# Attention heads that share the projected keys and values in a macaron block

**Profiler page.** The page is one execution under the profiler, slowest core; times in us unless marked ns, Lnnn a source line. Parts: engine busy times, 40 slices in busy tenths (PEclk is TensorE's granted clock), DMA queues, the critical chain, the costliest instruction groups (busy, mean ns, idle before and its releaser), DMA issues.

```text
span 1022.4 us, 28246 instructions
## 1 busy us (share of the span) xinstructions
PE 845.6 (83%) x9985; PEld 589.7 (58%) x9985; DVE 828.7 (81%) x1523; ACT 641.9 (63%) x1232; POOL 634.7 (62%) x626
## 2 busy tenths in 40 slices
PE   1199963799999999999999999999999988269970
PEld 1188951256556556555655555555565687269970
DVE  6756585699999999999999999999999866625562
ACT  2276742677777777777777677678777753147640
POOL 4840625378778778777877767777786822470614
PEclk9999986899999999999999999999999998569995
DMA  9843211000000000000000000000000000043222
GB/s 255 217 125 88 74 46 26 0 2 2 2 0 1 0 0 0 0 0 1 1 2 1 0 0 0 0 0 0 0 0 1 2 2 2 29 120 102 72 71 56
DMA packets 50771, 33.15 MB, mean 32 GB/s; under 512 B 5096, under 2 KB 48256, under 8 KB 50704
## 3 DMA queue, kind: packets, MB, share of 16 engines
q1 hardware_dynamic: 46608, 23.83, 8.7%
q0 software_dynamic: 4096, 8.40, 2.9%
HBM read 17.79 MB, written 14.42 MB: 32 GB/s over the span
## 4 chain that ended last, share of the span: by engine, by line
PE 62%; DVE 14%; issue 7%; POOL 7%; ACT 6%; DMA 2%; ACTq 0%; POOLq 0%; DVEq 0%; SPq 0%
PE bank L990 8%; PE bank L991 8%; PE bank L1005 8%; PE duo L974 7%; PE bank L1007 4%; PE bank L974 3%; POOL sorted_in L447 3%; PE bank L741 3%; PE bank L743 3%; PE bank L742 3%; ACT work L670 3%; POOL heads L460 3%; PE bank L834 2%; DVE work L1384 2%; DVE work L1365 2%
## 5 line engine op out<-in xcount | busy, mean ns | idle before, releaser
L515 POOL TENSOR_TENSOR work<-work 128x512 f16<-128x512 f32 x221 | 239.2, 1095 | 127.4 <-ACT work L698 127.4
L1374 DVE TENSOR_REDUCE tilemax<-duo 128x1 f32<-128x512 f32 x320 | 206.3, 673 | 10.6 <-PE duo L974 10.6
L698 ACT ACTIVATE work<-bank 128x512 f32<-128x512 f32 x256 | 152.1, 594 | 97.7 <-PE bank L991 96.1
L990 PE MATMUL bank<-work 128*128 128x512 f16 x512 | 194.7, 380 | 15.8 <-DVE work L1384 14.7
L991 PE MATMUL bank<-work 128*128 128x512 f16 x512 | 194.0, 379 | 0.0
L460 POOL DMA_INDIRECT heads<-sorted_out,slot x64 | 65.3, 1021 | 124.5 <-DMA sorted_out<-work 106.3
L1374 DVE TENSOR_REDUCE tilemax<-bank 128x1 f32<-128x512 f32 x192 | 129.5, 674 | 1.6 <-PE bank L974 0.6
L974 PE MATMUL duo<-work 128*128 128x512 f16 x320 | 122.2, 382 | 1.7 <-DVE work L1361 1.7
L515 POOL TENSOR_TENSOR plow<-xl 128x512 f16<-128x512 f32 x95 | 107.1, 1142 | 19.0 <-ACT xl L698 19.0
L1005 PE MATMUL bank<-work 128*128 128x129 f16 x1024 | 114.4, 220 | 0.4 <-ACT acc_sb L687 0.4
L1262 DVE TENSOR_TENSOR work<-work 128x512 f16<-128x512 f32 x92 | 63.3, 691 | 60.6 <-ACT work L593 59.2
(11 more groups left out here) (229 smaller groups left out, 2438.3 us busy)
## 6 DMA issues: line engine op xcount, KB each, us to landing
heads<-sorted_in SPq DMA_DIRECT2D x44, 128.0 KB, 3.0
sorted_out<-work SPq DMA_DIRECT2D x44, 128.0 KB, 1.8
heads<-ffn_w SPq DMA_DIRECT2D x8, 512.0 KB, 7.3
sorted_in<-work SPq DMA_DIRECT2D x24, 128.0 KB, 2.1
x<-attn_z SPq DMA_DIRECT2D x4, 256.0 KB, 4.3
sorted_in<-heads,slot POOLq DMA_INDIRECT x64, 2.2
heads<-sorted_out,slot POOLq DMA_INDIRECT x64, 2.5
y<-x SPq DMA_DIRECT2D x4, 256.0 KB, 2.4
```

The costliest lines, as they stand in the source:

```text
L515: pool.tensor_tensor(plow[s % RING], prob[s % RING], hi, ALU.subtract).then_inc(plow_pool, 1)
L698: act.activation(prob[s % RING], bank[3 + s % 2][:, :], ACT.Exp, scale=SCALE).then_inc(exp_done, 1)
L990: pe.matmul(bank[3 + s % 2][:, :], k1[i][:, c], q1[i][:, t], start=True, stop=False)
L1374: dve.tensor_reduce(tilemax[i][:, n:n + 1], extra(f)[:, :], AX.X, ALU.max).then_inc(smax_red, 1)
```

**Old kernel.**

| what | us |
|---|---|
| median of 3 runs | 1020.15 (1017.1 to 1020.48) |
| profiled execution, its own time | 1024.12 |
| its span in the profile | 1022.4 |
| busy: PE / DVE / ACT / POOL | 845.6 / 828.7 / 641.9 / 634.7 |
| DVE row maxima (L1374), 512 reductions | 206.3 + 129.5 |
| PE scores (L990, L991), 1024 matmuls | 194.7 + 194.0 |
| first and last preparation of a head's values (L962) start at | 197.5 and 804.3 |

**Reference program.**

```python
def attn(z, wq, wk, wv, fcq_w, fcq_b, fck_w, fck_b, fcv_w, fcv_b, fco_w, fco_b):
    q = z @ wq @ fcq_w + fcq_b            # 128 -> 64 -> 16 heads of 64
    k = z @ wk @ fck_w + fck_b
    v = z @ wv @ fcv_w + fcv_b
    q, k, v = (t.reshape(b, n, 16, 64) for t in (q, k, v))
    scores = jnp.einsum('bihd,bjhd->bhij', q, k) / 8
    out = jnp.einsum('bhij,bjhd->bihd', softmax(scores), v)
    return out.reshape(b, n, 1024) @ fco_w + fco_b

def ffn(x, gate_w, w1, b1, w2, b2):
    top_w, top_idx = jax.lax.top_k(x @ gate_w, 2)
    combine = zeros.at[rows, top_idx].add(softmax(top_w))
    h = gelu(jnp.einsum('td,edf->tef', x, w1) + b1)
    y = jnp.einsum('tef,efd->ted', h, w2) + b2
    return jnp.einsum('ted,te->td', y, combine)

x = x + 0.5 * ffn(layernorm(x))
x = x + attn(layernorm(x))
x = x + 0.5 * ffn(layernorm(x))
```

**Modification.** For each head the product Fq Fk^T (128 wide with its two halves, in place of the two 64-wide factors) and the product Fv Fo are computed once, beside the first pass of the expert network, in float32 from turned weights. A head then needs one projected query row (`q1`, `q2`); the keys `u[1]` with `keys_h` and the values `vv` are the shared first projections, one set per sequence. The row maxima are reduced 1024 wide over a pair of banks, 8 per head in place of 16; the terms of the bias are added to them as `shift`. The maxima row is written by a DMA of SP into one row of `q2`, where DVE multiplied it by a mask before. The value product has three matmuls of 65, 64 and 65 columns in place of two of 129 and 65, with sums over both halves in PSUM, so that GpSimd's addition goes away. The layer norm and the projections are all done before the first head, and some transfers share semaphores in pairs.

```diff
-        FILLS = [('q', 0), ('k', 0), ('q', 1), ('m', 0), ('k', 1), ('m', 1), ('m', 2), ('m', 3), ('m', 4), ('m', 5), ('m', 6), ('m', 7), ('m', 8), ('m', 9), ('m', 10), ('m', 11), ('m', 12), ('m', 13), ('m', 14), ('m', 15), ('r', 0), ('v', 0)]
+        FILLS = [('q', 0)] + [('m', n) for n in range(JB)] + [('r', 0)]
+        PE_FILLS = [([], [0]), ([], []), ([1], []), ([], [2]), ([3], []), ([], []), ([4], []), ([5], []), ([6], []), ([], []), ([7], []), ([8], []), ([], []), ([9], []), ([], []), ([], [])]
+        ACT_FILLS = [[0], [], [], [], [], [], [], [], [], [], [], [], [], [9], [], []]
+        DVE_FILLS = [[], [0], [1], [2], [3], [], [4], [5], [6], [], [7], [8], [], [], [], []]
...
-        ACC_STEP, ADD_STEP, NORM_STEP = (4, 5, 13)
+        ACC_STEP, NORM_STEP = (4, 9)
         DVE_SPLITS = (10, 13, 15)
...
         def extra(i):
-            return bank[5 + i % 3]
+            return duo[i % 2]
...
+            def max_row(h):
+                sp.wait_ge(maxrows_ready, h + 1)
+                sp.dma_start(q2[h % 2][DK:DK + 1, :],
+                             maxrows[h % 2][DK:DK + JB, :]).then_inc(mrow_in, 16)
...
             # ACT, beside the first pass
-            blocks(0, aside=tuple((ASIDE[c], lambda c=c: attn_high(c)) for c in range(4)))
+            blocks(0, aside=tuple((c + 1, lambda c=c: attn_high(c)) for c in range(12)))
...
             # PE, beside the first pass
-            blocks(0)
-            values_bias()
+            blocks(0, aside=tuple((c + 1, lambda c=c: attn_weights(c)) for c in range(14)))
...
+            def attn_weights(c):
+                if c < 3:
+                    wait(pe, turned_read, c)
...
+                elif c < 7:
+                    if c == 3:
+                        pe.wait_ge(turned_read, 3)
+                    else:
+                        pe.wait_ge(gl_split, c - 3)
+                    for n in range(4):
+                        h = (c - 3) // 2 + 2 * ((c - 3) % 2 * 4 + n)
+                        last = pe.matmul(bank[7][:, n * P:(n + 1) * P], of_head(0, h), of_head(1, h), start=(n == 0),
+                                         stop=True, skip_group_check=True)
+                    last.then_inc(g_done, 1)
+                elif c < 11:
+                    if c == 7:
+                        pe.wait_ge(gl_split, 4)
+                    else:
+                        pe.wait_ge(fo_low, c - 7)
...
             # PE, per head
+                    for c in range(HALVES):
+                        uu = u[0][:, b * SEQ + c * TGW:b * SEQ + (c + 1) * TGW]
+                        half = dst[:, c * TGW:(c + 1) * TGW]
+                        pe.matmul(half, gh_, uu, start=True, stop=False)
+                        last = pe.matmul(half, gl_, uu, start=False, stop=True)
+                    last.then_inc(q_done, 1)
...
             def scores(h, i, b, s):
                 if s == 0:
-                    pe.wait_ge(mrow_ready, h + 1)
+                    pe.wait_ge(q_lo, h + 1)
+                    pe.wait_ge(mrow_in, 16 * (h + 1))
...
             # DVE, beside the first pass
-            blocks(0, aside=tuple((ASIDE[c] + 1, lambda c=c: attn_low(c)) for c in range(4)))
+            blocks(0, aside=tuple((c + 1 if c == 0 else c + 4, lambda c=c: attn_low(c)) for c in range(11)))
...
             # DVE, per head
                 elif kind == "m":
-                    dve.wait_ge(smax_done, STEPS * x_ + n + 1)
-                    dve.tensor_reduce(tilemax[i][:, n:n + 1], extra(f)[:, :], AX.X, ALU.max).then_inc(smax_red, 1)
+                    dve.wait_ge(smax_done, JB * x_ + n + 1)
+                    dve.tensor_reduce(tilemax[i][:, n:n + 1], extra(f), AX.X, ALU.max).then_inc(smax_red, 1)
+                    if n == JB - 1:
...
+                        dve.tensor_tensor(rowmax[:, :], tilemax[i][:, :], c, ALU.add).then_inc(rowmax_ready, 1)
+                        dve.wait_ge(rowmax_ready, x_ + 1)
+                        dve.tensor_tensor(negmax[i][:, DK:DK + JB], c, rowmax[:, :], ALU.subtract).then_inc(negmax_ready, 1)
-                elif kind == "r":
-                    dve.wait_ge(maxrows_ready, x_ + 1)
-                    dve.tensor_tensor(q2[i][DK:DK + JB, :].rearrange("p (t c) -> p t c", c=P),
-                                      maxrows[i][DK:DK + JB, :].unsqueeze(1).to_broadcast([JB, JB, P]),
-                                      tilemask[DK:DK + JB, :, :], ALU.mult).then_inc(mrow_ready, 1)
```

More of the change, by code:

```diff
@@ L37, in macaron_block @@
     VW = 2 * DK + 1
+    AW = DK + 1
+    MTILES = 10
     PAIRS = H * DK // P
@@ L89, in macaron_block @@
         falling = sb("falling", [P, E], F32)
[L90 to L94, removed]
+        bcol = sb("bcol", [P, 3, PAIRS], F32)
+        qbias = sb("qbias", [P, H], F32)
+        hbias = [sb(f"hbias{i}", [P, 1], F32) for i in range(2)]
+        shift_h = sb("shift_h", [P, H], F16)
+        shift_l = sb("shift_l", [P, H], F16)
+        shift0 = sb("shift0", [P, H], F32)
+        shift = sb("shift", [P, BATCH, H, JB], F32)
+        rowmax = sb("rowmax", [P, JB], F32)
         obias = sb("obias", [P, D], F32)
@@ L166, in macaron_block @@
         brow32 = view(5632, F + D)
[L167 to L173, removed]
+        brows = work[0:PAIRS, 0:3 * P].rearrange("p (w c) -> p w c", w=3)
+        q1 = [view(1024 * i, 512, F16) for i in range(2)]
+        q2 = [view(1024 * i + 512, 512, F16) for i in range(2)]
         VPITCH = 132
-        vv = [view(4096 + i * JB * VPITCH // 2, JB * VPITCH // 2, F16)
-              .rearrange("p (j c) -> p j c", j=JB) for i in range(2)]
+        vv = [view(2048 + i * JB * VPITCH // 2, JB * VPITCH // 2, F16)
+              .rearrange("p (j c) -> p j c", j=JB) for i in range(BATCH)]
         prob = [view(5184 + 512 * i, 512) for i in range(4)]
@@ L208, in macaron_block @@
         scattered = [sem(f"scattered{i}") for i in range(2 * PARTS)]
-        xb_in = [[sem(f"xb_in{i}_{g}") for g in range(NG)] for i in range(PARTS)]
+        LOADS = [[g] for g in range(2)] + [list(range(g, g + 2)) for g in range(2, NG, 2)]
+        xb_in = [[sem(f"xb_in{i}_{n}") for n in range(len(LOADS))] for i in range(PARTS)]
         xb_turned, xbh_ready, xbl_ready = sem("xb_turned"), sem("xbh_ready"), sem("xbl_ready")
@@ L266, in logit_bank, with four_rows, load_of @@
+        def four_rows(n):
+            return slice(n // 2 * DK, n // 2 * DK + DK), slice(n % 2 * 4 * D, (n % 2 + 1) * 4 * D)
+        def load_of(g):
+            return next(n for n, groups in enumerate(LOADS) if g in groups)
         def logit_bank(i):
@@ L270, in u_bank @@
         def u_bank(i):
-            return bank[i if i < 6 else (i - 6) % 5]
+            return bank[i % 4]
         def extra(i):
-            return bank[5 + i % 3]
+            return duo[i % 2]
         def run_heads(eng, head):
-            head(0, 0, 0, first=True)
-            head(1, 1, 0)
+            head(0, 0, (0, 0, 0), first=True)
+            head(1, 1, (0, 0, 0))
             for b in range(BATCH):
[L282 to L286, removed]
+                if b > 0:
+                    head(b * H, 0, (b - 1, b, b))
+                    head(b * H + 1, 1, (b, b, b))
+                with eng.Fori(b * H // 2 + 1, (b + 1) * H // 2 - 1) as p:
+                    head(2 * p, 0, (b, b, b))
+                    head(2 * p + 1, 1, (b, b, b))
+                head((b + 1) * H - 2, 0, (b, b, b))
+                head((b + 1) * H - 1, 1, (b, b, b + 1), last=b == BATCH - 1)
         def column(eng, x_, b):
@@ L343, in _ @@
                 sp.dma_start(brow32[r:r + E, F:F + D], b2).then_inc(rows_in, 16)
[L344 to L348, removed]
+            for w, b in enumerate((fcq_b, fck_b, fcv_b)):
+                sp.dma_start(brows[:, w, :], b.rearrange("(k p) -> k p", p=P)).then_inc(rows_in, 16)
             zero_sorted(1)
@@ L351, in _ @@
                 sp.dma_start(pw32[:, w, :], m).then_inc(attn_in, 16)
[L352 to L356, removed]
+            for w, m in enumerate((fcq_w, fck_w, fcv_w)):
+                sp.dma_start(fqkv_32[:, w, :], m).then_inc(attn_in, 16)
             sp.dma_start(fo_32.rearrange("p (k e) -> p k e", e=D),
@@ L382, in store_y @@
                              ysb[(NG * i + g) % 3][:, 0:n * D].rearrange("p (b d) -> p b d", d=D)).then_inc(y_stored[(NG * i + g) % 3], 16)
+            def max_row(h):
+                sp.wait_ge(maxrows_ready, h + 1)
+                sp.dma_start(q2[h % 2][DK:DK + 1, :],
+                             maxrows[h % 2][DK:DK + JB, :]).then_inc(mrow_in, 16)
             for k in range(2):
+                if k == 1:
+                    for h in range(NH):
+                        max_row(h)
                 load_blocks(PARTS * k)
@@ L500, in _ @@
                                obias[:, :].unsqueeze(1).to_broadcast([P, NT, D]), ALU.add).then_inc(xbias_added, 1)
-            def add_acc(h):
-                pool.wait_ge(acc_out, h + 1)
```

(177 more changed lines are left out.)

330 lines of the change are left out of this document (131 added, 199 removed).

**Predicted.** The prediction took heads to be bound by a loop through the row maxima of about 19 us; minus 15 us there, plus 28 in the first pass and about 6 before the heads, its stated sum plus 19, gave 1038 us, range 995 to 1062.

**After the run.** The edit cost 8.6% of the run time.

The changed kernel takes 1106.7 us (median of 4 runs, 1104.64 to 1109.24), the kernel before 1019.97 us (4 runs). The ratio is 1.0858, with an interval of 1.0827 to 1.0889: about 87 us slower. The profiled execution of the changed kernel has a span of 1102.9 us, 80.5 us more than the 1022.4 us of before.

A forecast was written before the change was run, and what follows sets the result against it.

The forecast's parts named there:

- The direction: Whole kernel: slower, 1038 us forecast; chances were slower 0.62, faster 0.32, same 0.06.
- the first pass, put at 28 us more: First expert pass: PE's aside work waits block by block for ACT and DVE, plus 28 us.
- the heads, put at 15 us less: 32 heads: the order of work takes most of the throughput saving, leaving 15 us off.
- the stretch between: Before the first head: projections and shifts add about 6 us.
- about ten blocks: First pass: two gelus, low part and aside split between asides make some 4.5 us of a 1.7 us block.
- three more: First pass: three further blocks, said to grow by less than the ten; no separate size given.
- the chain through the row of maxima: Heads: query row, subtraction, reductions, normalisation, split, small operations, turn and DMA gate the next head; about 19 us.
- what the engines save: Heads: throughput alone would allow about 17.5 us a head, some 60 us less in all.
- the eight reductions: Heads' loop on DVE: eight 1024-wide reductions, estimated at 1.2 us each, 9.5 us in the chain.
- The normalisation: Heads' loop: DVE's normalisation stands between the reductions, 0.9 us.
- the split: Heads' loop: one DVE split stands between the reductions, 1.2 us.
- The other side: Heads: reductions run ahead of the loop, heads become PE-bound at 17.6 us, ending near 996 us; faster had 0.32.

**Why the prediction was right or wrong.**

**The main cause.** The changed kernel is 87 us slower first of all because the products of the attention weights were set between the blocks of the first expert pass, so that each one waits for the block that runs beside it, and because those for the biases are slow in themselves. That pass grew from 47 to 104 us, 57 of the 80.5 us by which the profiled span grew. With the same instructions dealt out to every second block it took 80 us, and the kernel 1080.7 in place of 1106.7; with seven eighths of the one-column bias products left out (and with them the biases of 14 heads) their two blocks took 10 us in place of 26, and the kernel 1093.5. The second cause is the closed chain of each head: the row of maxima of the next head must land before its first scores, and VectorE's normalisation and one split stood in the middle of it. With these two moved behind the last maximum the kernel took 1055.3 us. With all three edits, the biases of 14 heads left out, it took 1013.0, against 1016.9 for the kernel before in the same runs, and the first pass 63 us.

**The direction was right, for the reasons given; the size was not.** I forecast 1038 us with a range up to 1062, and it took 1106.7. Two terms of the sum failed: the first pass, put at 28 us more, grew by 57, and the heads, put at 15 us less, grew by 20. (The terms, with 6 us for the stretch between, add up to 1039 and not 1038.)

**The first pass: right mechanism, mis-sized by half.** I said that about ten blocks would take 4.5 us in place of 1.7, because TensorE waits there for two gelus, a low part and a split, and that three more would take less; the 28 us are the ten blocks alone. It was 57. Three things were missing. First, while TensorE waits its granted clock falls (0.88 and 0.77 over the two halves of the pass, 1.00 before), and where it has fallen a block's matmuls of 128 columns follow each other in 0.11 us in place of 0.06: seven blocks from 75.2 to 114.6 us took 5.6 us each. How much of these 1.1 us a block is the clock's was not tested by itself. Second, I had no term for the bias products; the blocks that hold them stood in the sum as ordinary ones. They are 48 float32 matmuls of one column each, and took two stretches of 8.7 us; the two blocks that hold them took 13.6 and 12.8 us, together 17 us over the 4.5 that I gave them, and 4.9 and 5.1 us with only six of the products left. Third, the three lighter blocks took 3.8 to 4.3 us each, together 7 us more than 1.7 each, and the sum had them at nothing.

The price of a bias product hardly depends on its columns: the trace has two records for each, and at a clock of 1.00 six records took 0.67 us, 0.11 each, where 16 records of 128 float32 columns took 2.05 us, 0.13 each. At 0.50, the lower of the clock's two levels (1.2 GHz), six took 1.28 us. So at full clock all 96 would take about 10.7 us, an estimate from the 0.67, and the rest of the 17.4 is the clock's. A float32 weight load lasts 188 ns at full clock (about 280 on average in the changed kernel's clock), a float16 one 98 ns, and loads fill 17.2 of the 17.4 us; that they set the pace is a reading of these rows and was not tested. The Trainium skill, "TensorE: Matmul & The Clock Gate", section "Weight-path perf modes — Fast Weight Load (FWL) and DoubleRow", says that the fast weight load is not used for float32; the trace's 188 against 98 ns go with it, and no run here tests the reason.

**The heads: right loop, wrong sign.** I expected the chain through the row of maxima to take most of what the engines save, estimated it at 19 us, and took 15 us off over 32 heads. It measured 19.85 us at full clock, against 19.56 before, and the heads grew by 20 us. The loop was the right mechanism, and moving two operations out of it showed it: the same instructions then took 18.5 us a head. Within the loop the term most off is that of the eight reductions: 10.3 us with their waits in place of 9.5, because VectorE waits 0.85 us a head there for TensorE's products. The normalisation was taken at 0.9 us and its product alone took 1.48, because it met GpSimd's work, but the split took 0.7 in place of 1.2, so that the two together took 2.4 us in place of 2.1. And I had no term for the clock: TensorE's idle time ahead of the turn of the maxima, 2.0 us a head, is followed by a fall of its clock in some heads: 11 of 31 take 20.5 to 21.2 us, together 13 us more than 11 undisturbed ones.

The effect of the clock inside the heads was not tested by itself: the edit that shortens the loop also ends the idle time. Of its 53 us in the heads, 12 are the difference between the average (20.25) and an undisturbed head (19.85), and 41 that between 19.85 and 18.54, each over 31 heads.

**The stretch ahead of the first head: right.** I expected 6 us for norm, projections and shifts; the first query is 8.7 us further from the last gather, and 4 us of that come back in a shorter preparation of the first head.

**The other side.** I named heads at 17.6 us, limited by TensorE, as the way to 996 us. Even with the loop shortened they took 18.5, with TensorE busy 96% of the time: the waits around the query row and the turn remain.

**What to carry to other kernels.**

Work that is set between the blocks of a pipeline is not free because the engine has gaps: if it goes back and forth between engines that run the pipeline itself, each trip costs a whole pass through the block. Give it a block of distance (24 us of the pass here for moving the same instructions), and count small float32 products by their number and not by their columns (48 of one column took 17.4 us here). When a change takes work off two busy engines, look next for the closed chain from one iteration to the next, and move out of it what the next iteration does not need; here that was worth 53 us of the heads with nothing left out.

**What the runs showed that was not expected.**

VectorE's normalisation product (both inputs in SBUF, 128 x 512 in float32) took 691 to 1529 ns, with a median of 1475, in the changed kernel, where it stands at step 9 of a head's steps 0 to 15, and 691 to 693 ns where it was moved to step 12. Its durations (min/median/max) in these two:

```profile
L1443 DVE TENSOR_TENSOR heads<-acc_sb,rsum x32: 691/1475/1529, 293.5 to 906.7; 128x512 f32 x24, 128x512 f32<-128x512 f32 x8
...
L1443 DVE TENSOR_TENSOR heads<-acc_sb,rsum x32: 691/692/693, 302.5 to 859.9; 128x512 f32 x24, 128x512 f32<-128x512 f32 x8
```

GpSimd's timeline in the changed kernel, around the product at 518.31:

```profile
517.20 2.04 POOL L517 TENSOR_TENSOR work<-work 128x512 f16<-128x512 f32 x2
520.34 1.04 POOL L517 TENSOR_TENSOR work<-work 128x512 f16<-128x512 f32 x1 [1.10 <-ACT work L696]
```

GpSimd's second operation runs from about 518.2 to 519.2, and the product, alone 0.69 us, ends at 519.79, some 0.6 us after it. In a head with the product at step 12, GpSimd stands idle from 413.3 to 415.6 us beside a product that starts at 413.95 and takes 0.69. The kernel before shows the same in its splits: one at 508.41 took 1.31 us beside GpSimd's operation of 508.12 to 509.16. At 511.90 it went the other way: the split took 0.69 us, and GpSimd's operation, begun at 511.95, took 1.54 in place of 1.04. The reductions, which read PSUM, stay at 1.21 us beside GpSimd's work. The Trainium skill, "SBUF — State Buffer", section "SBUF: two separate sides", says that a VectorE operation with two SBUF inputs and a GpSimd operation that reads SBUF exclude each other for a whole instruction, and that the one that starts first goes on; the trace agrees, with 1475 against 692 ns. So a shift of steps that puts VectorE's operation where GpSimd is idle halves it, and here it lay in the closed chain.

TensorE's clock also fell while it was busy throughout: in the first stretch of one-column products (114.4 to 123.4 us) it was busy for 8.83 of 9.00 us at a granted clock of 0.61: 1.00 up to 116.4 and 0.50, the lower of its two levels, from 117.4 on. With six such products in place of 48 the clock stayed at 1.00 there, and a matmul record lasted 247 ns in the median.

```profile
114.40:123.40 9.00, 8.83 (x51) 8.81 (x52) 0.12 (x1) 0.00 (x0) 0.00 (x0) 0.61 0.01 2
```
